# Fetching sixteen of every third group's rows with single transfers from SyncE

**Profiler page.** One profiled execution on the slowest core, in us unless ns is written; L12 is line 12 of the kernel. 1 busy time (PEld: TensorE's weight loads), 2 busy tenths in 40 slices (PEclk: granted clock), 3 DMA queues, 4 the chain that ended last, 5 costly groups with the idle time before them and its releaser, 6 DMA issues. The chain is left out here.

```text
span 3720.5 us, 76572 instructions
## 1 busy us (share of the span) xinstructions
PE 2956.7 (79%) x21228; PEld 2088.7 (56%) x21228; DVE 1688.3 (45%) x6065; ACT 1479.0 (40%) x4653; POOL 1959.6 (53%) x2036
## 2 busy tenths in 40 slices
PE   8687777777777777777777777777668999999998
PEld 6464444444444444444444444444347898888898
DVE  6254444444444444444444444444466554563222
ACT  5343333333333333333333333333336564554332
POOL 6346556555655655665565565556444444432321
PEclk9798888888888888888888888888758999999999
DMA  6557777677667777776767777776565666666664
GB/s 220 173 160 190 197 190 191 188 195 195 188 189 194 195 188 189 192 197 189 192 188 196 191 190 190 192 197 188 154 225 157 203 199 198 188 178 186 191 184 134
DMA packets 292075, 701.47 MB, mean 189 GB/s; under 512 B 44040, under 2 KB 139679, under 8 KB 291796
## 3 DMA queue, kind: packets, MB, share of 16 engines
q0 software_dynamic: 151888, 456.15, 45.6%
q1 hardware_dynamic: 140036, 243.55, 22.1%
HBM read 633.18 MB, written 66.36 MB: 188 GB/s over the span
## 5 line engine op out<-in xcount | busy, mean ns | idle before, releaser
L257 POOL DMA_INDIRECT e_kv<-d_kv,idx x1566 | 1494.9, 955 | 1075.0 <-remote 525.7
L497 PE MATMUL psK<-consts,e_kv 128*128 128x128 f32 x3132 | 609.2, 327 | 105.7 <-DVE e_kT L392 80.3
L392 DVE COPY e_kT<-psK 128x384 f32<-128x384 f32 x522 | 289.1, 554 | 738.4 <-remote 701.9
L497 PEld LDWEIGHTS psK<-consts,e_kv 128*128 128x128 f32 x3132 | 410.3, 163 | 257.2 <-issue 124.8
L321 ACT ACTIVATE e_prob<-psD,e_small 128x384 f32<-128x384 f32 x261 | 151.7, 581 | 758.2 <-issue 373.7
L306 ACT COPY e_kT<-psK 128x384 f32<-128x384 f32 x522 | 250.1, 479 | 506.3 <-remote 492.8
L2035 PE MATMUL f_psY<-f_w,f_hT 128*128 x1680 | 396.0, 389 | 44.6 <-ACT f_hT L1627 29.9
L1559 POOL DMA_INDIRECT out<-f_y,f_whose x105 | 166.4, 1585 | 469.8 <-DVE f_y L1893 309.1
L534 PE MATMUL psA<-e_kv,e_probT 128*32 128x128 f32 x6264 | 370.3, 291 | 48.1 <-issue 40.2
L1627 ACT ACTIVATE f_hT<-f_psH,f_b 128x128 f32<-128x128 f32 x840 | 237.5, 372 | 413.5 <-PE f_psH L2022 344.2
L2022 PE MATMUL f_psH<-f_xT,f_w 128*128 128x128 f32 x3360 | 401.5, 279 | 0.0
(11 more groups left out here) (292 smaller groups left out, 4312.7 us busy)
## 6 DMA issues: line engine op xcount, KB each, us to landing
f_w<-in_W SPq DMA_DIRECT2D x113, 1024.0 KB
e_rows<-d_feat SPq DMA_DIRECT2D x174, 288.0 KB
e_kv<-d_kv,idx POOLq DMA_INDIRECT x1566
d_accs<-e_accs SPq DMA_DIRECT2D x87, 195.0 KB
f_xs<-d_xs SPq DMA_DIRECT2D x105, 132.5 KB
d_kv<-p_kv SPq DMA_DIRECT2D x48, 256.0 KB, 2.1
p_x<-in_x SPq DMA_DIRECT2D x49, 128.0 KB, 2.9
n_v<-d_kv SPq DMA_DIRECT2D x49, 128.0 KB
```

The source lines that it names most:

```text
L257: pool.indirect_dma_start(out=kv[g.slot][:, t, :], out_offset=None, in_=kv_dram[:, :], in_offset=bass.IndirectOffsetOnAxis(ap=idx[g.slot][ ...
L392: dve.tensor_copy(kT[a.slot % 2][:, 0, j * GH:(j + 1) * GH], psK[:, 0, 0:GH]).then_inc(s_kTv, 1)
L497: mm = pe.transpose(psK[:, half, t * P:(t + 1) * P], kv[a.slot][:, third * TS + t, half * P:(half + 1) * P], ident)
```

**Timings so far.**

| what | value |
|---|---|
| median of 3 runs | 3722.39 us (3721.51 to 3722.72) |
| the profiled execution: time, span | 3722.39 us, 3720.5 us |
| TensorE, VectorE, ScalarE, GpSimd busy | 79%, 45%, 40%, 53% of the span |
| edge pass: gathers of GpSimd, first to last start | 128.0 us to 2643.1 us |
| edge pass, 1000 to 1600 us: TensorE, VectorE, ScalarE, GpSimd busy | 450.3, 264.3, 218.2, 359.5 us of 600 |
| granted TensorE clock there | 0.84 of full speed |
| DMA engines busy there | 0.71 |

**Computes.**

```python
Q = (enh @ Wq + bq).reshape(N, H, D)
K = (enh @ Wk + bk).reshape(N, H, D)
V = (enh @ Wv + bv).reshape(N, H, D)
mod_k = K[src] + 0.2 * rel[:, None, :]
scores = jnp.einsum('ehd,ehd->eh', Q[dst], mod_k) / D ** 0.5
seg_max = jax.ops.segment_max(scores, dst, num_segments=N)
ex = jnp.exp(scores - seg_max[dst])
denom = jax.ops.segment_sum(ex, dst, num_segments=N)
w = ex / denom[dst]
agg = jax.ops.segment_sum(w[:, :, None] * V[src], dst, num_segments=N)
```

**Change tried.** In groups whose number is a multiple of three, the last of the six gathers of GpSimd covers partitions 0 to 111. The rows of partitions 112 to 127 are fetched by SyncE: for each, it loads the index from `idx` in SBUF into a register and starts a transfer of the one row. TensorE waits for these sixteen transfers as well before it transposes the group, and ScalarE before it overwrites the indices. SyncE's program is rewritten in steps of groups; at a group g that is a multiple of three it stores the sums of groups g-9 to g-7, then loads the features of the block g+3 to g+5, and then fetches the rows of group g. The wait ahead of the features is for VectorE to have read the features of groups up to g-1.

```diff
+SINGLE = 16
...
         @blk.sync
         def _(sp):
+            def one_by_one(g):
+
+                if g.first >= U:
+                    sp.wait_ge(s_agg, g.t - (U - 1))
+                    hold(sp, s_idx, g.t - (U - 1))
+                for p in range(P - SINGLE, P):
+                    r = sp.value_load(idx[g.slot][p:p + 1, TG - 1:TG], min_val=0, max_val=N - 1)
+                    sp.dma_start(kv[g.slot][p:p + 1, TG - 1, :], kv_dram[bass.ds(r, 1), :]).then_inc(s_one[g.slot // HB], 16)
+
+            def features(slot, block):
+                for c in range(2):
+                    sp.dma_start(rows[slot][c * HW:(c + 1) * HW, :, :, :].rearrange("p g k e -> p (g k e)"),
+                                 feat_dram[c:c + 1, bass.ds(block, HB), :, :].rearrange(
+                                     "a g k e -> a (g k e)").to_broadcast([HW, HB * 2 * GH])
+                                 ).then_inc(s_rows[slot], 16)
+
             def step(T):
-                o = T(3)
...
-                g = T(0)
-                if g.live:
-
-                    if g.first >= 2:
-                        hold(sp, s_oh, g.t * (2 * HB) - 2 * HB)
...
-            pipeline(sp, NHB, 0, 3, U // HB, 5, step)
+                o, n, g = T(3 * HB), T(-HB), T(0)
+                first = g.slot % HB == 0
+                if first and o.live:
+                    hold(sp, s_acc, o.t * 2 + 2 * HB)
+                    sp.dma_start(accs_dram[bass.ds(o.t, HB), :, :].rearrange("g p x -> p g x"),
+                                 accs[o.slot // HB][:, :, :]).then_inc(s_out[o.slot // HB], 16)
+                if first and n.live:
+                    if n.first >= 2 * HB:
+                        hold(sp, s_oh, n.t * 2 - 2 * HB)
+                    features(n.slot // HB, n.t)
+                if first and g.live:
+                    one_by_one(g)
+            features(0, 0)
+            pipeline(sp, NG, 0, 3 * HB, U, WARM + 4, step)
...
         @blk.gpsimd
...
                     for t in range(TG):
+                        many = P - SINGLE if t == TG - 1 and g.slot % HB == 0 else P
                         pool.indirect_dma_start(
-                            out=kv[g.slot][:, t, :], out_offset=None, in_=kv_dram[:, :],
-                            in_offset=bass.IndirectOffsetOnAxis(ap=idx[g.slot][:, t:t + 1], axis=0),
+                            out=kv[g.slot][0:many, t, :], out_offset=None, in_=kv_dram[:, :],
+                            in_offset=bass.IndirectOffsetOnAxis(ap=idx[g.slot][0:many, t:t + 1], axis=0),
                         ).then_inc(s_kv[g.slot], 16)
...
         @blk.scalar
...
                     act.wait_ge(s_kv[n.slot], n.rnd * (16 * TG))
+                    if n.slot % HB == 0:
+                        act.wait_ge(s_one[n.slot // HB], n.rnd * (16 * SINGLE))
...
         @blk.tensor
...
                     pe.wait_ge(s_kv[a.slot], (a.rnd + 1) * (16 * TG))
+                    if a.slot % HB == 0:
+                        pe.wait_ge(s_one[a.slot // HB], (a.rnd + 1) * (16 * SINGLE))
                     k_turned(0)
                     k_turned(1)
```

More of the change, by code:

```diff
@@ L190, in edge_pass @@
     s_kv = [sem(f"es_kv{i}") for i in range(U)]
+    s_one = [sem(f"es_one{i}") for i in range(U // HB)]
     s_out = [sem(f"es_out{i}") for i in range(U // HB)]
@@ L226, in _ @@
         def _(sp):
-            def step(T):
-                o = T(3)
[L229 to L232, removed]
-                g = T(0)
-                if g.live:
-                    if g.first >= 2:
-                        hold(sp, s_oh, g.t * (2 * HB) - 2 * HB)
[L238 to L242, removed]
```

**Forecast.** SyncE's serial row requests, not GpSimd, were to hold up TensorE in every third group of the edge pass. 3,722 + 1,270 of waits - 170 given back made about 4,820 us, range 4,350 to 5,280 us.

**Effect.** The edit cost 38.8% of the run time.

| | median | range, runs |
|---|---|---|
| before | 3730.91 us | 3718.86 to 3760.87, 10 |
| with the change | 5184.39 us | 5171.52 to 5195.11, 10 |

The ratio is 1.388 with a 95% interval of 1.384 to 1.392. The kernel lost 1,453 us, 16.7 us in each of the 87 blocks of three groups.

A forecast was written before the change was run, and what follows sets the result against it.

The forecast's parts named there:

- GpSimd was not the limit: Edge pass: GpSimd waits 2.47 us each group for a buffer, so taking sixteen rows from its gather saves nothing.
- The place in SyncE's program: SyncE asks for group g's rows only behind the next block's features, which wait until VectorE has read group g-1's.
- 1.1 us for a row, 17.6 us for sixteen: SyncE's register loads and issues, one after the other: 1.1 us a row, 17.6 us for sixteen.
- 1.4 us a row: Slower case for SyncE's load and issue of a row: the kernel would take about 5,240 us.
- 0.7 us a row: Faster case for SyncE's load and issue: TensorE's wait would be 8.2 us and the time about 4,300 us.
- 2.1 us to land: Time for the last single row to land after SyncE's issues, about 2.1 us.
- 5.1 us of slack: Time left from the end of SyncE's feature issues until TensorE wants to transpose group g, 5.1 us.
- the forecast was 14.6 us: TensorE's wait for the single rows in every third group: 17.6 + 2.1 - 5.1 = 14.6 us.
- 2 us of each block given back: With TensorE resting, its clock may rise and GpSimd and DMA disturb less: 2 us per three groups, 170 us.
- 1,270 us forecast: TensorE's added waiting for single rows over all 87 groups in which SyncE fetches them: +1,270 us.

**Why the prediction was right, and which terms were off.**

The main cause of the loss: SyncE fetches sixteen rows one after another, each with a register load ahead of it, and its program lets it begin only when VectorE has read the features of the group before, one step ahead of the moment at which TensorE wants the rows. TensorE then waits 19.3 us in every third group, 1,644 us in 85 waits of the trace, and the kernel lost 1,453 us. Both the place in the program and the time of a row are needed for this. With the rows asked for three steps earlier two thirds of the loss are gone; the last third stays because SyncE then needs 34.9 us for its round and three groups take 29.7 us. At the old place, but with no register loads, nine tenths are gone.

- **GpSimd was not the limit, so relieving it gains nothing.** Right. It had waited 2.47 us in a group for a free buffer before. A gather of 112 partitions took 0.935 us and one of 128 took 0.946 us, and the six transfers of a group still start 1.25 us apart. The Trainium skill, "Trainium Kernel Development and Optimization", section Key Constraints, says that issuing from several engines "only saves the sequencer's issue time"; here the 87 shorter gathers saved GpSimd about 1 us of 1,495 us, and nothing waited for it.
- **The place in SyncE's program puts the requests on the path, behind the features of the next block.** Right, for two thirds of the loss. With the sixteen rows ahead of the features the kernel took 4,286 us, 481 us over the kernel before timed beside it, in place of 1,453; with SyncE's rewritten program but no single rows it took 3,804 us against 3,805 us. With the rows ahead of the features and only eight of them it took 3,846 us, 46 us over the kernel before: what the place did not explain was SyncE's own time for the rows.
- **1.1 us for a row, 17.6 us for sixteen, beginning as soon as the features are issued.** This is the term that was too small. Sixteen issues and the fifteen loads between them took 19.4 us in the block looked at, 1.3 us from one issue to the next; two issues with a register load between them had shown 1.2 us before. Ahead of them 4.3 us pass between the end of the feature issues and the first row's issue, in which SyncE passes two waits and loads the first index; the forecast had 1.1 us for this. Three instructions there, of 17 to 29 ns in the median, took 0.69 to 0.71 us each. The block is a usual one: over seventy blocks the medians are 4.3 and 19.4 us. Together it is 23.7 us and not 17.6 us, or 1.5 us a row; the forecast had priced 1.4 us a row at 5,240 us. (Its sum for 0.7 us a row comes to 4,265 us and not 4,300 us.)
- **2.1 us to land, 5.1 us of slack.** Both a little off: 1.35 us from the last issue's end to TensorE's start, and 6.0 us of slack (1552.64 to 1558.62). The Trainium skill, "Perfetto Trace Analysis", section DMA Instruction — HWDGE (DVE, Sync), says that the profile's time of such an instruction ends before the data have moved; the trace agrees, with 1.35 us between that end and TensorE's start. The 2.1 us were those of another transfer, of 256 KB. The sum with measured terms is 4.3 + 19.4 + 1.35 - 6.0 = 19.1 us, and TensorE waited 19.06 us there; the forecast was 14.6 us.
- **2 us of each block given back.** Right in size: the two profiled executions, of 3,722 and 5,200 us, are 1,477 us apart and TensorE waited 1,644 us, so 167 us came back, 1.9 us a block. That the size came out is in part luck, for the reason given for it was half wrong. The granted clock did not rise: it fell from 0.84 to 0.68 over 600 us, and was 0.50 in the waits. What comes back is in the first step after a wait, 7.4 us in the mean and not 9.6 us. In the block looked at it took 6.9 us, with TensorE busy all through, GpSimd silent and the DMA engines 9% busy. Whether it is their silence that makes the step short was not isolated.
- **The cost per row is the register load, not the transfer.** The forecast did not split them. With sixteen transfers of fixed rows and no register loads at the same place, the kernel lost 145 us, a tenth.

So the direction and the mechanism held, and the wait was mis-sized: 1,270 us forecast, 1,644 us in the trace. By the block looked at, SyncE's time for the batch was 6.1 us too small, 531 us in 87 blocks, less 1.6 us a block, 140 us, for the shorter landing and the longer slack. The change timed again on another chip took 5,295 us, where the kernel before took 3,800 us instead of 3,731 us; the loss of 1,495 us is close to the first, but this time lies above 5,280 us, the upper end of the forecast range.

**What to carry to other kernels.**

Before work is moved to an idle engine, ask two things of the profile: does anything wait for the engine that is relieved, and what stands ahead of the new work in the idle engine's own program. SyncE ran its program in order here, so a request that needed only an old event was held up by a wait that stood in front of it: 1,453 us lost behind the wait, 481 us ahead of it. Then sum the engine's round: at 1.9 us a row beside busy neighbours, sixteen rows took 30.5 us and did not fit in the 29.7 us of three groups, and so were not free in the earlier place either.

**What the hardware showed.**

- A single row with its index loaded into a register costs SyncE more while GpSimd issues its gathers: 19.4 us for sixteen (1.2 us each) with TensorE waiting, 30.5 us (1.9 us each) with the rows fetched ahead of the features, and 18.4 us for eight (2.3 us each) with eight fetched ahead. The traces tell the neighbours apart. With the sixteen rows ahead of the features, TensorE busy and GpSimd silent, the mean from the end of one row's issue to the end of the next is 1.2 us; with both busy it is 2.3 us. With eight rows ahead of the features it is 1.4 and 2.9 us. With TensorE waiting in the kernel with the change it is 1.25 us while GpSimd is silent and 1.5 us while it issues. (An engine counts as silent when busy for less than 5% of such a stretch, and as busy above 30%.) So the slowing goes with the gathers and not with TensorE's work; whether by their issuing or by the data that they move was not separated. The instructions' own medians hardly differ. These are SyncE's loads, arithmetic and bound tests on the register, first of the kernel with the change, then of the one with sixteen rows ahead of the features (ns: shortest, median, longest):

```profile
L235 SPq SEQ_ASSERT  x626: 2/18/1393, 399.6 to 2199.8; - x157
L235 SPq TENSOR_LOAD <-idx x625: 2/502/736, 401.0 to 2199.6; - x157
L235 SPq FUSED_REGOPS  x625: 2/152/1394, 401.5 to 2199.6; - x157
```

```profile
L235 SPq TENSOR_LOAD <-idx x820: 3/498/1432, 401.4 to 2196.8; - x164
L235 SPq FUSED_REGOPS  x820: 2/152/728, 402.8 to 2196.9; - x164
L235 SPq SEQ_ASSERT  x820: 2/18/732, 402.9 to 2197.6; - x164
```

  The medians are the same, and single instructions of 18 or 152 ns in the median reach 1.39 us in the one kernel and 0.73 us in the other. So the extra time does not come from each load being slower; it lies in pauses of some instructions or between them. What makes the pauses was not tried.
- Sixteen plain transfers of one 2 KB row, with no register load between them, issue in 4.9 us from SyncE, 0.30 us each.
- Cutting an indirect gather of 2 KB rows from 128 to 112 partitions saved 11 ns of its 0.946 us on GpSimd.
